# One loop for the maxima and the sums over edges in the last layer of a graph network

### What does this kernel compute?

```python
a_src = jnp.einsum('nhc,hc->nh', xp, att_src)
a_dst = jnp.einsum('nhc,hc->nh', xp, att_dst)
alpha = jax.nn.leaky_relu(a_src[src] + a_dst[dst], NEG_SLOPE)
m = jax.ops.segment_max(alpha, dst, num_segments=n)
ea = jnp.exp(alpha - m[dst])
denom = jax.ops.segment_sum(ea, dst, num_segments=n)
attn = ea / (denom[dst] + 1e-16)
msg = xp[src] * attn[..., None]
out = jax.ops.segment_sum(msg, dst, num_segments=n)
return out.mean(axis=1) + bias_gat
```

### What does the change do?

Both loops become one (`l3_stream`). In one iteration VectorE handles group g+2 of the maxima and group g of the sums: it splits g+2, forms the bounds of g for the group's window only (`window`), forms the weights, reduces and merges g+2, and forms the messages of g. The bases of the windows are loaded into registers before the product. The window of the table goes through one TensorE transpose. TensorE's sums of a group stand in four pieces of two tiles, with other work between them. The matrix of matches `of` moves from VectorE to ScalarE (nine activations). ScalarE's copy of the summed rows stands at the end of its group, and GpSimd's accumulating store stands behind the gathers of five groups later. The second block is left empty, and `l3_bounds` stays. The flag that picks this path has two more conditions on the windows, and `l3_scores` stores one more table.

```diff
+            step(dve, dve.tensor_tensor(span[:, 0:NG - 2], all_ends[:, 2:NG, 0], all_ends[:, 0:NG - 2, 1], ALU.subtract))
+            step(dve, dve.tensor_reduce(widest[:], span[:, 0:NG - 2], AX.X, ALU.min))
+            step(dve, dve.tensor_scalar(apart[:], widest[:], 0.0, None, ALU.is_gt))
+            step(dve, dve.tensor_tensor(t.flag3[:], t.flag3[:], apart[:], ALU.mult))
+            step(dve, dve.tensor_tensor(span[:, 0:NG - 1], all_ends[:, 1:NG, 0], all_ends[:, 0:NG - 1, 0], ALU.subtract))
+            step(dve, dve.tensor_reduce(widest[:], span[:, 0:NG - 1], AX.X, ALU.min))
+            step(dve, dve.tensor_scalar(apart[:], widest[:], 0.0, None, ALU.is_ge))
+            step(dve, dve.tensor_tensor(t.flag3[:], t.flag3[:], apart[:], ALU.mult))
...
+            step(dve, dve.tensor_copy(ends[:, :, 0:HEADS], a_all[:, :, HEADS:2 * HEADS]))
+            step(dve, dve.tensor_copy(ends[:, :, HEADS:2 * HEADS], a_all[:, :, 0:HEADS]))
...
-def l3_max_narrow(k, t, ctx):
+def l3_streamed(k, t, ctx):
+
+    return Path()
+
+
+def l3_stream(k, t, ctx):
 
...
+    top_win = k.sb("s_top_win", [P, P], F32, ctx)
+    mx = k.sb("s_mx", [P, HEADS], F32, ctx)
+    dm_rest = k.sb("s_dm_rest", [P, 2, 2 * HEADS], F32, ctx)
+    win = k.sb("s_win", [P, PARTS, 2 * HEADS], BF16, ctx)
+    at = [k.sb(f"s_at{b}", [P, TILES, P], BF16, ctx) for b in range(2)]
+    of = [k.sb(f"s_of{b}", [P, TILES, P], F32, ctx) for b in range(2)]
+    off = k.sb("s_off", [P, TILES, P], F32, ctx)
+    al = k.sb("s_al", [P, TILES, HEADS], F32, ctx)
+    msg = [k.sb(f"s_msg{b}", [P, TILES, WM], F32, ctx) for b in range(2)]
+    rows = [k.sb(f"s_rows{b}", [P, WM], F32, ctx) for b in range(2)]
+    p_turn = k.ps("s_turn", ctx, (K, GROUP), BF16)
+    ps = [k.ps(f"s_ps{n}", ctx, (P, QUARTS, GROUP // QUARTS)) for n in range(PASSES)]
+    p_small, p_dm, p_sum = k.ps("s_psmall", ctx), k.ps("s_pdm", ctx), k.ps("s_psum", ctx)
+    p_put, p_win, p_top = p_small[0:HEADS, 0:P], p_small[:, P:2 * P], p_small[:, 2 * P:2 * P + NB * HEADS]
...
+        def load_e(g, b):
+            w = sp.value_load(t.base[0:1, bass.ds(g, 1)], min_val=0, max_val=N)
+            sp.dma_start(ends[b][:], t.l3_ends[bass.ds(w, P), :]).then_inc(loaded_e[b], 16)
+            sp.dma_start(row_e[b][:], t.dst_rel[bass.ds(g, 1), :].rearrange("g n -> (g n)").partition_broadcast(P)).then_inc(
+                loaded_e[b], 16)
...
+        with sp.Fori(0, NITER - 2) as i:
             for b in range(2):
-                sp.wait_ge(gathered[b], (i + 1) * (16 * TILES))
+                g = i * 2 + b
+                sp.wait_ge(gathered[b], (i + 2) * (16 * TILES))
                 waited(sp, sp_tick)
-                sp.wait_ge(neq_done, i * 2 + (b + 1))
+                sp.wait_ge(neq_done, g + 3)
                 waited(sp, sp_tick)
-                load(i * 2 + (b + 2), b)
+                load(g + 4, b)
+                sp.wait_ge(dm_done, g + 1)
+                waited(sp, sp_tick)
+                sp.wait_ge(at_done, g + 1)
+                waited(sp, sp_tick)
+                load_e(g + 2, b)
...
+        def add_rows(g, b):
+            w = pool.value_load(t.base[0:1, bass.ds(g, 1)], min_val=0, max_val=N)
+            pool.wait_ge(rows_ready, g + 2)
+            pool.wait_ge(added, (g + 1) * 16)
+            pool.sem_inc(rows_free, 1)
+            pool.dma_start(t.l3_dst[bass.ds(w, P), :], rows[b][:], accum_op=ALU.add).then_inc(added, 16)
...
+        with pool.Fori(0, NITER - 3) as i:
+                g = i * 2 + b
+                pool.wait_ge(loaded[1 - b], (i + (b + 3)) * (16 * LOADS))
+                pool.wait_ge(split_done, g + 4)
+                pool.wait_ge(kept, g + 4)
                 waited(pool, tick)
-                gather(b)
+                gather(1 - b)
+                add_rows(g, b)
...
+        def reduces(m):
+
+            for a in range(PASSES):
+                dve.wait_ge(mm_done, m * PASSES + (a + 1))
+                dve.tensor_reduce(red[:, a, :], ps[a][:], AX.X, ALU.max).then_inc(red_done, 1)
+            dve.wait_ge(red_done, m * PASSES + PASSES)
+            dve.tensor_tensor(spread[:], over(red[:].rearrange("p a q -> p q a").unsqueeze(3), [P, QUARTS, PASSES, HP]),
+                              over(own[:].unsqueeze(1).unsqueeze(1), [P, QUARTS, PASSES, HP]),
+                              ALU.mult).then_inc(spread_done, 1)
+
+        def bases(m, g):
+
+            lows = [dve.value_load(t.base4[0:1, bass.ds(m, 1), n:n + 1].rearrange("p g q -> p (g q)"), min_val=0, max_val=N)
+                    for n in range(QUARTS)]
+            return lows, dve.value_load(t.base[0:1, bass.ds(g, 1)], min_val=0, max_val=N)
+
+        def merge(m, lows):
+
+            step = steps(merge_step, m * QUARTS)
+            dve.wait_ge(placed, m + 1)
+            for n, w in enumerate(lows):
+                step(dve.tensor_tensor(top[:, bass.ds(w, NARROW)], top[:, bass.ds(w, NARROW)],
+                                       p_put[:, n * NARROW:(n + 1) * NARROW], ALU.max))
+            dve.sem_inc(merged, 1)
+
+        def pick_window(w):
+
+            dve.tensor_copy(top_win[0:HEADS], top[:, bass.ds(w, P)]).then_inc(window_picked, 1)
+
+        def window(g, b, turn):
+
+            step = steps(dm_step, g * 7)
+            dve.wait_ge(loaded_e[b], turn * (16 * LOADS))
+            dve.wait_ge(window_turned, g + 1)
+            dm = ends[b]
+            step(dve.tensor_tensor(mx[:], p_win[:, 0:HEADS], dm[:, HEADS:2 * HEADS], ALU.max))
+            step(dve.tensor_tensor(mx[:], mx[:], dm[:, 0:HEADS], ALU.add))
+            step(dve.scalar_tensor_tensor(out=dm[:, HEADS:2 * HEADS], in0=mx[:], scalar=0.2, in1=mx[:],
+                                          op0=ALU.mult, op1=ALU.max))
+            step(dve.tensor_copy(win[:, 0], dm[:]))
+            step(dve.tensor_tensor(dm_rest[:, 0], dm[:], win[:, 0], ALU.subtract))
+            step(dve.tensor_copy(win[:, 1], dm_rest[:, 0]))
+            step(dve.tensor_tensor(dm_rest[:, 1], dm_rest[:, 0], win[:, 1], ALU.subtract))
+            dve.tensor_copy(win[:, 2], dm_rest[:, 1]).then_inc(dm_done, 1)
+
+        def match_at(g, b, turn):
+
+            dve.wait_ge(loaded_e[b], turn * (16 * LOADS))
+            dve.tensor_scalar(at[b][:].rearrange("p u e -> p (u e)"), row_e[b][:], t.lane[:, 0:1], None,
+                              ALU.is_equal).then_inc(at_done, 1)
+
+        def alpha(g):
+
+            step = steps(al_step, g * 2)
+            x = t.x_edge[:, bass.ds(g * TILES, TILES), :]
+            dm = p_dm[:, 0:TILES * 2 * HEADS].rearrange("p (u a) -> p u a", u=TILES)
+            dve.wait_ge(kept, g + 1)
+            dve.wait_ge(fetched, g + 1)
+            step(dve.tensor_tensor(al[:], x[:, :, D:W], dm[:, :, 0:HEADS], ALU.add))
+            step(dve.scalar_tensor_tensor(out=al[:], in0=al[:], scalar=0.2, in1=al[:], op0=ALU.mult, op1=ALU.max))
+            dve.tensor_tensor(al[:], al[:], dm[:, :, HEADS:2 * HEADS], ALU.subtract).then_inc(al_done, 1)
+
+        def message(g, b):
+
+            x, m = t.x_edge[:, bass.ds(g * TILES, TILES), :], msg[b]
+            dve.wait_ge(exp_done, g + 1)
+            dve.tensor_tensor(m[:, :, 0:HEADS * D].rearrange("p u (h d) -> p u h d", d=D),
+                              over(x[:, :, 0:D].unsqueeze(2), [P, TILES, HEADS, D]),
+                              over(m[:, :, HEADS * D:WM].unsqueeze(3), [P, TILES, HEADS, D]),
+                              ALU.mult).then_inc(msg_done, 1)
+
+        prepare(0, 0, 1)
+        reduces(0)
+        prepare(1, 1, 1)
+        merge(0, bases(0, 0)[0])
+        reduces(1)
+        match_at(0, 0, 1)
+        lows, low = bases(1, 0)
+        merge(1, lows)
+        pick_window(low)
+        with dve.Fori(0, NITER - 1) as i:
             for b in range(2):
                 g = i * 2 + b
+                prepare(g + 2, b, i + 2)
+                window(g, b, i + 1)
+                match_at(g + 1, 1 - b, i + (b + 1))
+                alpha(g)
+                reduces(g + 2)
+                lows, low = bases(g + 2, g + 1)
+                message(g, b)
+                merge(g + 2, lows)
+                pick_window(low)
+        window(NG - 2, 0, NITER)
+        pick_window(dve.value_load(t.base[0:1, NG - 1:NG], min_val=0, max_val=N))
+        alpha(NG - 2)
+        message(NG - 2, 0)
+        match_at(NG - 1, 1, NITER)
+        window(NG - 1, 1, NITER)
+        alpha(NG - 1)
+        message(NG - 1, 1)
...
+        def weights(g, b):
+
+            act.wait_ge(al_done, g + 1)
+            act.wait_ge(sum_done, g + 1)
+            act.activation(msg[b][:, :, HEADS * D:WM], al[:], ACT.Exp).then_inc(exp_done, 1)
+
+        def match_of(g, b, first=False):
+
+            act.wait_ge(sum_done, g + 1)
+            if not first:
+                act.wait_ge(of_done, g)
+            for u in range(TILES):
+                ins_ = act.activation(off[:, u, :], t.iota_f[:], ACT.Square,
```

(210 more changed lines are left out.)

64 lines of the change are left out of this document (40 added, 24 removed).

### Where does the old version spend its time?

The page is one execution under the profiler, slowest core; times in us unless marked ns, Lnnn a source line. Parts: engine busy times, 40 slices in busy tenths (PEclk is TensorE's granted clock), DMA queues, the critical chain, the costliest instruction groups (busy, mean ns, idle before and its releaser), DMA issues. The chain is left out here.

```text
span 3580.6 us, 94162 instructions
## 1 busy us (share of the span) xinstructions
PE 2316.8 (65%) x31556; PEld 1777.7 (50%) x31556; DVE 2614.4 (73%) x4979; ACT 1270.2 (35%) x3255; POOL 2150.0 (60%) x2075
## 2 busy tenths in 40 slices
PE   2687888888806888888888298883233333288644
PEld 1577777777703444444444298882122222177532
DVE  2499999999837999999998398993344444389632
ACT  0366666666603444444444022221222222011011
POOL 0188888888816777777777288881677777211100
PEclk9999999999957787777877599995555555599855
DMA  3344444444441111111112654552211111344400
GB/s 50 91 66 69 64 66 69 62 68 69 61 66 35 25 27 26 25 29 25 25 28 22 68 87 74 81 83 25 31 23 24 23 23 24 72 84 83 103 0 5
DMA packets 388292, 177.26 MB, mean 50 GB/s; under 512 B 306451, under 2 KB 342259, under 8 KB 388214
## 3 DMA queue, kind: packets, MB, share of 16 engines
q0 software_dynamic: 127376, 49.28, 16.6%
q1 hardware_dynamic: 260870, 127.47, 15.9%
HBM read 135.34 MB, written 41.24 MB: 49 GB/s over the span
## 5 line engine op out<-in xcount | busy, mean ns | idle before, releaser
L739 POOL DMA_INDIRECT l_src<-w_rows_s,w_to x416 | 699.4, 1681 | 161.7 <-issue 119.1
L753 DVE TENSOR_SCALAR w_oh<-w_row_s,node_id 128x1024 bf16<-128x1024 f16 x1325 | 565.5, 493 | 12.2 <-DMA w_emb<-in_embU 11.8
L1676 PE MATMUL w_pg<-w_wa,w_featT 64*128 64x384 f32 x1680 | 480.5, 677 | 121.5 <-DVE w_prod L1543 118.7
L886 PE MATMUL w_p_g<-h2p,w_oh 128*128 128x96 bf16 x10600 | 490.3, 207 | 104.9 <-DVE w_oh L753 104.9
L2611 POOL DMA_INDIRECT n_xg<-t_x,n_idx x432 | 407.7, 944 | 224.1 <-issue 125.8
L886 PEld LDWEIGHTS w_p_g<-h2p,w_oh 128*128 128x128 bf16 x10600 | 465.8, 99 | 137.2 <-DVE w_oh L753 120.4
L1429 POOL DMA_INDIRECT w_xg<-t_x,w_idx x432 | 417.3, 966 | 163.6 <-issue 153.8
L1543 DVE TENSOR_TENSOR w_prod<-w_pg,hid 128x768 f32<-128x768 f32 x416 | 394.6, 948 | 25.1 <-PE w_pg L1676 25.1
L1971 POOL DMA_INDIRECT l_src<-w_rows,w_to x156 | 343.2, 2200 | 85.3 <-issue 42.5
L1552 DVE TENSOR_REDUCE w_out<-w_prod 128x48 f32<-128x768 f32 x416 | 383.5, 942 | 0.0
L1676 PEld LDWEIGHTS w_pg<-w_wa,w_featT 64*128 64x128 f32 x1680 | 171.1, 238 | 294.7 <-DVE w_prod L1543 251.4
(11 more groups left out here) (322 smaller groups left out, 4164.5 us busy)
## 6 DMA issues: line engine op xcount, KB each, us to landing
w_row_s<-src_row SPq DMA_DIRECT2D x108, 256.0 KB
w_row_d<-dst_rel SPq DMA_DIRECT2D x108, 256.0 KB
w_row<-dst_rel SPq DMA_DIRECT2D x108, 256.0 KB
w_feat<-in_edge_feat SPq DMA_DIRECT2D x54, 128.0 KB
w_xg<-t_x,w_idx POOLq DMA_INDIRECT x432, 2.4
n_xg<-t_x,n_idx POOLq DMA_INDIRECT x432
l_dst<-w_rows POOLq DMA_DIRECT2D x52, 132.0 KB, 3.4
l_src<-w_rows_s,w_to POOLq DMA_INDIRECT x416
```

Of the source, the lines that this page charges most:

```text
L739: pool.indirect_dma_start(out=t.l0_src[n][:], out_offset=bass.IndirectOffsetOnAxis(ap=to[b][:, u:u + 1], axis=0), in_=rows_s[b][:, u, :], ...
L753: ins_ = dve.tensor_scalar(oh[c][:, j, :], row_s[b][:], t.node_id[:, c * BC + j:c * BC + j + 1], None, ALU.is_equal)
L886: mm = pe.matmul(p_g[b][:, u, :], oh[c][:, j, u * P:(u + 1) * P], t.h2p[:, c * BC + j].rearrange("p a d -> p (a d)"), start=False, stop=False)
L1676: pe.matmul(p_g[u % 2][:, h, 0:HALF], x[r:r + 64], wa[r:r + 64].rearrange("k m w c -> k (m w c)"), start=True, stop=True).then_inc(g_done, 1)
```

### What were the times without the change?

| | |
|---|---|
| time, median of 3 runs | 3583.92 us (3579.2 to 3585.41) |
| profiled execution: time, span | 3582.23 us, 3580.6 us |
| busy share of the span: PE, DVE, ACT, POOL | 65%, 73%, 35%, 60% |
| loop of maxima: first load issued | 2520.1 us |
| copy of the finished table of maxima | 3069.4 us |
| zeroing of the sums in DRAM, at the head of the second loop | 3105.1 us |
| sums in DRAM read back for the nodes | 3386.0 us |
| one group's 16 sum products (TensorE): steady, and first group | 3.80 us, 6.17 us |
| VectorE's gap between two merges, one split step | 0.84 us, 0.2 us |

### What did the forecast say?

VectorE with its waits was to bound the one loop at 14 us per group: 20 + 49 groups of 14 + 25 = 731 us, plus 12 us extras, 743 against 830, saving 87: 3497 us, range 3425 to 3575.

### Did it help?

Change in run time: +2.8%.

| | before | after |
|---|---|---|
| time, median of 3 runs | 3583.92 us | 3683.01 us (3680.07 to 3683.1) |
| ratio after / before | | 1.028, interval 1.026 to 1.0299 |
| span of the profiled execution | 3580.6 us | 3681.4 us |
| first load of the (first) loop | 2520.1 us | 2527.5 us |
| sums read back from DRAM | 3386.0 us | 3487.1 us |

The change costs 99 us (100.8 us between the two profiled spans). Nearly all of it lies in the stretch that was rewritten: 3386.0 - 2520.1 = 865.9 us from the first load to the read-back before, 3487.1 - 2527.5 = 959.6 us after. The other 7 us are ahead of it, where the flag has two more conditions and one more table is stored.

The account below looks back on a forecast made before the run.

Parts of the forecast that it names:

- VectorE's busy time: In the one loop, VectorE's reductions, product, match, split, window steps, merges and copy were put at 10.3 us busy per group.
- The register loads: VectorE's base loads, standing before the product in its order, were to cost 1 to 3.5 us per group.
- the likeliest case: In the one loop, VectorE with its waits was to set 14 us per group, within 12.6 to 15.8.
- The waits for TensorE: TensorE's sums, in one queue with window turn, fetch and scores, were to add 1 to 2 us of waits per group.
- The sum: 20 us of start, 49 groups of 14 and a tail of 25: 731 us in place of 549 + 281.
- the case that I named for the other side: Loads wholly exposed, clock at half, VectorE and TensorE alternating at 16.5 us per group: 3620 us; slower was given 0.09.
- the start: The stretch of the one loop ahead of its 49 steady groups was put at 20 us.
- The tail: The short end of the one loop, after its 49 groups, was put at 25 us.
- the bounds with their barriers: Bounds and barriers were to take about 36 us, as before the change.
- its own upper case: The upper end of the group time set by VectorE with its waits: 15.8 us per group.
- GpSimd as the bound: GpSimd's group was to become 10.1 us plus one accumulating store, 11.3 to 12.1 us, below VectorE's.
- The store itself: GpSimd's one accumulating store per group was put at 1.2 to 2 us.

### Why was the prediction wrong: a chain between two engines, summed as if it were mostly hidden?

**What was forecast.** A saving of 87 us (3497 us, range 3425 to 3575), with slower at 9%. It came out 99 us slower, outside the range and on the other side.

**The main cause.** In the one loop, VectorE, TensorE and VectorE's register loads form a single chain that turns in 17.06 us, where the forecast had 14. The two loops before needed 10.1 and 4.9 us in their steady state, 15.0 together, so the one loop is 2.1 us per group slower than the two were. The chain is: VectorE's product of the messages 2.29; 8.75 in which TensorE does its sums in four pieces and, between them, the transpose of the window, the fetch of the bounds for the edges and the scores; VectorE's reductions of the scores and the small step behind them 2.58; five register loads with VectorE otherwise idle 3.44. It holds two separate losses, and the runs priced both. Without the loads the kernel took 3504.95 us (172 us less than the change, each against its own kernel before); with the same loads issued behind the product 3560.24 us (117 us less). With TensorE's sums behind the fetch and the scores, and the loads left where they are, it took 3556.28 us (121 us less). Each alone more than undoes the 99 us. So the loop is slow by where five loads and sixteen matrix products stand in their engines' orders, and by the low clock at which those products run there, not by the work in it.

**VectorE's busy time.** Forecast 10.3 us per group, called busy time; the trace has 9.15 busy and 1.3 in short gaps, 10.4. So the amount was right, but as a busy time it was 1.1 too high: the gaps between short instructions, which the forecast did not name, happen to fill the difference.

**The register loads.** This step failed. Forecast 1 to 3.5 us bare, of which the likeliest case holds about 2.3 (14 less 10.3 and 1.5 of waits). They cost 3.45 us, the top of the range. I had the reason written down, that they stand before the product in VectorE's order, and still gave a third of it away. Nothing hides them there: VectorE's last instruction ahead of them is 0.19 us long, and the next one is issued behind them.

**The waits for TensorE.** This step failed too. Forecast 1 to 2 us; measured 2.55 for the fetch and 0.59 for the scores, 3.1 together. Three of the sums' four pieces stand ahead of the fetch and all of them ahead of the scores, and the first three run slow: TensorE idles 5.4 us ahead of them, the granted clock over the loop is 0.70, between the levels of 1.2 and 2.4 GHz, and where the kernel before needed 0.95 us for as many products at full clock, they take 2.10, 1.96 and 1.48. With TensorE's idle time filled by unneeded products the clock was 0.93 and the kernel took 3621.42 us, 56 us less. Even there the pieces were all fast in one turn of three only, and these turns took 15.1 to 15.5 us in place of 17.06, with a wait for the fetch of 0.80. With the sums moved behind the fetch and the scores, at an unchanged clock of 0.69, the group took 14.9 and that wait 0.66. So either repair removes most of the wait for the fetch: it needs both the slow pieces and their place ahead of the fetch, and the two gains are not parts of a sum.

**The sum.** 10.3 + 2.3 + 1.5 made the forecast of 14; 10.4 + 3.45 + 3.1 makes 17. Both mis-sized terms lie on the same chain and erred the same way, and the case that I named for the other side, loads wholly exposed and a low clock at 16.5 us per group, was close to what happened. It deserved far more than 9%. The 3.06 us in 49 groups are 150 us of the 186 us between forecast and result. The rest is the start: from the first load to the first product of the messages 56 us pass, where the forecast had 20. The tail (31 us where it had 25) and the bounds with their barriers (37 us where it had 36) came out within 6 us. What makes the start long was not tried apart.

Two slips of arithmetic in the forecast change nothing: 10.3 + 1 + 1 is 12.3 and not 12.6, and its own upper case of 15.8 us per group makes 3585 us, above the 3575 of its range.

**GpSimd as the bound.** Forecast 11.3 to 12.1 us per group and out of play. Out of play it was: it waited 6 us per group for VectorE. But its floor was too low. The store itself was priced rightly: 1.03 us with about 0.4 of extra gap, where the forecast had 1.2 to 2. The term that was missing is a gather that is issued while the product of the messages runs: it takes 3.05 us in place of 0.94, 2.1 more in every group. With the loads behind the product and the sums last, GpSimd sets a group of 13.66 us, and leaving the loads out as well changes nothing (3510.06 and 3509.79 us). The best that was measured of this loop is then 2.1% below the kernel before, 75 us. It gives back 174 us of the change's loss, and not the 238 us that the two repairs would add up to.

**What was not to blame.** The row copy at the end of ScalarE's group and the store behind the gathers are not in the way: GpSimd's waits for that copy come to 3.7 us in 500. Nor is ScalarE with its nine more activations, which waits 8.5 us per group for TensorE.

### What carries over to other kernels?

When two loops become one, draw the chain that goes round once per group, engine by engine in program order, and sum that, beside each engine's busy time; a loop whose engines are all half idle is this chain. Put register loads behind a long instruction that is already issued, and put the products that nobody waits for behind those that somebody waits for, even when cutting them in pieces looks like fair interleaving. Where a piece ahead of an awaited product runs slow, look at the granted clock turn by turn, since a mean over the loop hides which turns are clean. Then price the next bound before counting two repairs as a sum.

### What did the runs show of the hardware?

- A load of one base from SBUF into a VectorE register costs 3.45 / 5 = 0.69 us, five in a row. Behind an issued instruction of 2.29 us, five of them left 1.41 us bare; ahead of it, all 3.45.
- A gather that GpSimd issues 0.06 us after VectorE's product starts takes 3.05 us in place of 0.94. It ends 0.82 us after the product: 2990.26 + 3.05 = 2993.31 against 2990.20 + 2.29 = 2992.49. The same 0.82 us stands in the kernel with only the sums moved (gather 3001.09 + 2.81, product 3000.79 + 2.29) and in the one with no loads (2998.56 + 2.61, product 2998.06 + 2.29), though these gathers start 0.30 and 0.50 us into the product. So the gather does not merely run slower beside the product: the later it starts, the shorter it is, and it is done a fixed time after the product's end. The product has two SBUF inputs, and a gather reads its indices from SBUF. The Trainium skill, page "SBUF — State Buffer", section "Who interferes with whom", says that a VectorE instruction with two SBUF inputs contends with a GpSimd instruction that reads SBUF, and that contention for the port pair that they share is an exclusive lock; the three traces agree. The same section reports that a `tensor_tensor`, as the product is, did not stall a DMA, which it explains by inference; for the gathers of this case the measurement says otherwise. That the reading of the indices is what is blocked was not tried by itself. In the changed kernel the product falls into a stretch in which GpSimd waits anyway (3008.71 to 3011.00 us, between a store at 3007.14 and a gather at 3014.76), so this cost nothing there.
